# Four drains of GpSimd inside the block, behind its row stores and between its scatters

**Trace summary.** One profiled execution on the slowest core, in us unless ns is written; L12 is line 12 of the kernel. 1 busy time (PEld: TensorE's weight loads), 2 busy tenths in 40 slices (PEclk: granted clock), 3 DMA queues, 4 the chain that ended last, 5 costly groups with the idle time before them and its releaser, 6 DMA issues.

```text
span 534.6 us, 21344 instructions
## 1 busy us (share of the span) xinstructions
PE 504.9 (94%) x8178; PEld 424.8 (79%) x8178; DVE 431.4 (81%) x1255; ACT 318.0 (59%) x713; POOL 374.7 (70%) x828
## 2 busy tenths in 40 slices
PE   7999999999999999999999999999989899999991
PEld 2578787788788888888888888787778799999990
DVE  6788889988888888887888676788887888898971
ACT  2535465556556555566666665554588777777770
POOL 6467887777686877878778676775745777666663
PEclk8999999999999999999999999999999999999997
DMA  6835041021220202112021120200140343222110
GB/s 158 223 106 150 18 135 52 13 62 33 68 59 26 65 25 77 37 47 65 26 78 41 31 65 13 65 14 18 48 112 34 92 122 98 76 77 77 38 40 10
DMA packets 53427, 34.66 MB, mean 65 GB/s; under 512 B 6002, under 2 KB 50750, under 8 KB 53328
## 3 DMA queue, kind: packets, MB, share of 16 engines
q1 hardware_dynamic: 48432, 24.72, 17.6%
q0 software_dynamic: 4320, 8.53, 4.5%
q10 hardware_dynamic: 576, 0.05, 0.1%
HBM read 24.16 MB, written 9.59 MB: 63 GB/s over the span
## 4 chain that ended last, share of the span: by engine, by line
PE 75%; DVE 14%; issue 3%; POOL 3%; ACT 2%; DMA 1%; POOLq 0%; ACTq 0%; DVEq 0%
PE PS L1251 14%; PE PS L1219 9%; PE PS L1202 8%; PE PS L1232 8%; PE PS L1189 5%; PE PS L1456 5%; PE PS L1460 5%; PE PS L1278 5%; PE PS L1444 3%; PE PS L1437 3%; DVE nm L640 3%; DVE rinv L648 2%; PE PS L1210 2%; PE PS L1183 1%; PE PS L1426 1%
## 5 line engine op out<-in xcount | busy, mean ns | idle before, releaser
L1023 ACT ACTIVATE shared<-PS 104x768 f32<-104x768 f32 x128 | 103.6, 809 | 68.6 <-PE PS L1232 68.4
L640 DVE TENSOR_REDUCE nm<-PS 128x8 f32<-128x616 f32 x128 | 101.9, 796 | 29.9 <-PE PS L1202 22.2
L1219 PE MATMUL PS<-xT,kbd 32*104 32x128 f32 x1536 | 115.8, 282 | 0.0
L1202 PE MATMUL PS<-kbd,xT 32*128 32x308 f32 x512 | 100.8, 470 | 0.0
L535 POOL DMA_INDIRECT out<-res,tin x71 | 74.9, 1055 | 34.0 <-DVE res L895 19.2
L1219 PEld LDWEIGHTS PS<-xT,kbd 32*104 32x104 f32 x1536 | 89.1, 164 | 0.1
L499 POOL DMA_INDIRECT rows<-X,pos_i x64 | 66.4, 1037 | 21.5 <-issue 8.2
L648 DVE RECIPROCAL rinv<-PS 128x128 f32<-128x128 f32 x64 | 61.2, 957 | 20.0 <-PE PS L1251 19.0
L1232 PEld LDWEIGHTS PS<-moving,pairsel 128*104 128x104 bf16 x768 | 55.8, 127 | 14.9 <-issue 12.3
L1232 PE MATMUL PS<-moving,pairsel 128*104 128x128 bf16 x768 | 66.3, 222 | 0.0
L1189 PE MATMUL PS<-maskneg,identb 128*128 128x308 bf16 x256 | 54.5, 295 | 2.2 <-DVE nm L640 2.0
(11 more groups left out here) (224 smaller groups left out, 1052.5 us busy)
## 6 DMA issues: line engine op xcount, KB each, us to landing
ctxq<-in_ctx SPq DMA_DIRECT2D x32, 154.0 KB
tin<-rows SPq DMA_DIRECT2D x71, 66.0 KB, 2.0
X<-in_x SPq DMA_DIRECT2D x7, 512.0 KB, 6.8
ctxp<-in_ctx SPq DMA_DIRECT2D x16, 154.0 KB
ctxq<-in_ctx SPq DMA_DIRECT2D x16, 104.0 KB
ctxq<-in_ctx SPq DMA_DIRECT2D x16, 102.0 KB
out<-res,tin POOLq DMA_INDIRECT x71, 2.4
w2n<-in_ew SPq DMA_DIRECT2D x1, 1024.0 KB, 5.6
```

What stands on the lines that cost most here:

```text
L640: nc.vector.tensor_reduce(nm[:, b % 2, 2 * u * GH:2 * (u + 1) * GH].rearrange("p (g i) -> p g i", g=2), PS[:, 0:2, 0:GK].rearrange("p g (i ...
L1023: nc.scalar.activation(PT[:, b % 2, 2 * u:2 * u + 2, :], PS[0:CR, 2 + 2 * u:4 + 2 * u, 0:CH * P], ACT.Exp, scale=float(1.0 / np.sqrt(HD))) ...
L1202: ins = nc.tensor.matmul(PS[:, v, 0:GK].rearrange("p (i k) -> p i k", k=SK), xT[r, q % 2, j * P:(j + 1) * P], kbd[r, q % 2, j, :, 0:SK], s ...
L1219: nc.tensor.matmul(PS[0:CR, 2 + g, c * P:(c + 1) * P], kbd[r, q % 2, j].rearrange("p i k -> p (i k)")[:, c * CR:(c + 1) * CR], xT[r, q % 2 ...
```

**Old kernel.**

| | before |
|---|---|
| time, median of 3 runs | 536.08 us (535.29 to 537.5) |
| profiled execution, span | 534.6 us |
| TensorE matmul busy | 504.9 us (94%) |
| VectorE busy | 431.4 us (81%) |
| GpSimd busy | 374.7 us (70%) |
| ScalarE busy | 318.0 us (59%) |
| mean granted TensorE clock | 0.986 |
| q0, the queue of GpSimd's indirect DMAs | 4320 packets, 8.53 MB |

**Reference program.**

```python
x = x + tanh(g_xattn) * cross_attention(ctx, layernorm(x), ctx, mask)   # 16 heads of 8, 77 keys
h = layernorm(layernorm(x)) * ln_gamma + ln_beta                        # of the new x
shared = silu(h @ ternary(shared_w1).T) @ ternary(shared_w2).T
probs = softmax(h @ router_w.T)                                         # 8 experts
top_prob, top_idx = max(probs), argmax(probs)
routed = silu(h @ ternary(expert_w1[top_idx]).T) @ ternary(expert_w2[top_idx]).T * top_prob
x = x + tanh(g_ffn) * (shared + routed)
```

**Change tried.** GpSimd executes a drain, an instruction of its own queue, at four places inside the block: behind the last row store, and behind the scatters of pairs 13, 23 and 31. Scatters of pairs 0 and 1 stand ahead of the last eight row stores. The drain that ends the block stays.

```diff
+RETIRE_AFTER = (13, 23, 31)
...
             scatter(0)
             scatter(1)
             for b in range(B - 2 * QB, B):
                 store_rows(b)
+            nc.gpsimd.drain()
             for n in range(2, NT // 2):
                 scatter(n)
+                if n in RETIRE_AFTER:
+                    nc.gpsimd.drain()
```

**Estimate beforehand.** TensorE was taken to bound the kernel nearly to its end, and GpSimd's closing drain the last stretch. The sum was 536.1 - 6.0 = 530.1 us; predicted 530.2 us, range 529.3 to 536.4 us.

**Outcome.** The kernel now needs 0.91% less time.

The change took 532.39 us (530.39 to 533.43, 6 runs) against 535.77 us for the kernel before, run beside it. The ratio is 0.9909, 95% interval [0.9885, 0.9932]: 4.9 us faster, 3.6 to 6.2 us by the interval. It is not the ratio of the two medians, which lie 3.4 us apart: single executions of either kernel differ by 2 to 3 us. The profiled execution's span is 528.6 us against 534.6 us.

The account below looks back on a forecast made before the run.

Parts of the forecast that it names:

- The drain pays per DMA, and the new ones lie off the path: GpSimd's queue: drain cost goes with DMAs issued since the last; new drains' delays of about 4 us pass unseen.
- the least slack: GpSimd's first new drain, at 423.6 us where GpSimd is behind, was said to have least room for delay.
- About 55 ns each: GpSimd's closing drain: estimated price per DMA, 7.4 us / 135 DMAs issued and none drained before.
- that wait set the end: Block's end: closing drain ends about 527.4 us, so SyncE's wait for landed scatters, 528.4 us, sets the end.
- 6.0 us saved: Block's end: GpSimd's closing drain, lasting to 534.4 us, no longer outlasts SyncE's 528.4 us.
- The strongest way to miss: GpSimd's drains: closing one costs the same regardless, four new ones at 7.4 us each delay scatters; 537 us.

**Why the prediction was right, and where its sum was off.**

The prediction was 530.2 us, range 529.3 to 536.4 us, faster by over 0.5% at 0.72; the kernel takes 532.39 us, ratio 0.9909.

**The main cause, shown.** The kernel before ended with GpSimd's closing drain, 7.4 us past its last scatter and 6.0 us past the landing of the data. How long it lasts goes with the number of indirect DMAs issued since the last drain: with the data already landed, 16, 20, 24, 68 and 112 DMAs held it for 1.354, 1.681, 2.007, 5.620 and 9.213 us, 0.082 us each, and none at all for 34 ns. The change leaves 7 of 135 to the end, and the closing drain ends 1.45 us past the last scatter. Pauses at the same places without drains left it at 7.4 us and the time at 536.4 us, ratio 1.0. With the drain behind the row stores alone and 67 scatters behind it, it was 5.55 us, and 1.6 us were gained. All these DMAs move 128 rows each, so whether the price is one per DMA or one per row stays open.

**"The drain pays per DMA, and the new ones lie off the path": right.** The drain behind the row stores held GpSimd for 5.6 us, those behind pairs 13, 23 and 31 1.9 to 2.4 us each, and in the whole second stage one tile's normalisation waited for its load, by 0.6 us. TensorE's end came 100.2 us behind the last row store with the drains as without them. One step of this part was off: it is the last new drain that had the least slack, and not the first, as is told below. GpSimd needs 2 x 1.29 = 2.6 us for a pair that TensorE delivers every 3.4 us, so it can make up at most about 0.8 us per pair when it is late.

**"About 55 ns each": too low.** It is 82 ns. The estimate divided the old closing drain by all 135 DMAs, but by the line from 16 to 112 DMAs that drain's 7.4 us stand for some 90 only. The new drains were therefore half as dear again (5.6 us against the 3.7 us forecast for the first), and the closing one ended 1.45 us past the last scatter, not 0.4 us: 7 x 0.082 is 0.6 us, but the drain ended no sooner than SyncE's wait for the data, at 528.4 us. Since the forecast let that wait set the end, the closing drain's longer time cost nothing, which was luck as far as the estimate goes. The drain behind pair 31, 1.9 us where 0.9 us was forecast, did tell in the sum.

**"6.0 us saved": the term that was mis-sized.** It measured 4.9 us (3.6 to 6.2), and 5.0 us in the trace from TensorE's end to the span's (12.0 us before, 7.0 us after). The timed interval alone does not exclude 6.0 us; the trace shows where the missing 0.9 us went, to the drain behind pair 31. The forecast weighed only the first drain's slack, against slots that come free 12 pairs later. The last drain's slack is another one: four pairs are left behind it, GpSimd's next scatter starts 1.6 us late against TensorE's end, and 0.9 us of that remains: its last scatter ends 5.31 us behind TensorE instead of 4.37 us. Without that one drain the distance is 4.37 us again, the closing drain with 23 DMAs takes 2.1 us, and the ratio is 0.9909 as well, so this drain brings nothing that the runs resolve. A drain late in the block with everything before it (128 DMAs behind pair 31 alone) gave all of the gain back: the last scatter ended 10.2 us behind TensorE, ratio 1.0002.

**The strongest way to miss, a fixed cost per drain: ruled out** by the 34 ns of a second drain directly behind a first.

**The profile's own 6.0 us** agree with the forecast by chance: 1.0 us of them is TensorE ending earlier in that execution, and 0.9 us of this was there at the last row store already, ahead of the first new drain.

The Trainium skill, page "DMA: Bandwidth & Descriptors", section "SWDGE vs HWDGE vs iDMA", says that for a DMA issued from GpSimd its own cores compute the descriptors and append them to rings in SBUF, while SyncE's and ScalarE's come from hardware without software in the loop. The traces agree as far as they go: SyncE, with 71 tile loads among its DMAs, all landed by then, drains in 7 ns, and GpSimd pays by the count. That the 82 ns are spent on those rings, no run here shows.

**What to carry to other kernels.**

A kernel that issues many DMAs from GpSimd can end with a drain that pays for each of them behind the last store. Look at the DRAIN rows of the block's end against the engine's last instruction, and put drains where GpSimd has idle time and enough work behind it to catch up, not next to the end. A pause costs nothing as far as the engine can make it up behind it: here at most 0.8 us per pair, and some 0.6 us over the last 12 pairs when a drain of 112 DMAs stood ahead of them. To size such a change, compare the stretch from a common event (TensorE's last matmul) to the end, since whole spans of single executions differ by a microsecond or more for other reasons (TensorE's end by 3.6 us over the eight traces).

**What the runs showed that was not expected.**

The cost is linear to 112 DMAs, but 128 and 135 of them, never drained, held the drain for only 6.9 and 7.4 us past the last scatter, where the line gives 10.5 and 11.1 us. Some 44 DMAs seem to be settled earlier. GpSimd's timeline of the kernel before has one mark that may belong to it: its 114th DMA.

```profile
488.44 1.13 POOL L535 DMA_INDIRECT out<-res,tin  x1 [0.30 <-issue]
490.48 1.03 POOL L535 DMA_INDIRECT out<-res,tin  x1 [0.92 <-DVE res L895]
492.20 0.99 POOL L535 DMA_INDIRECT out<-res,tin  x1 [0.68 <-issue]
493.88 1.02 POOL L535 DMA_INDIRECT out<-res,tin  x1 [0.69 <-DVE res L895]
```

The second scatter of a pair otherwise follows after 0.30 us; here it took 0.68 us. The kernel with only the late drain shows the same 0.68 us at its 114th DMA, and the one with pauses but no drains 0.59 us, though there the profile names VectorE's result as what was waited for. In the kernels with a drain inside the block ahead of it, that DMA follows after 0.30 us. That something is settled in bulk at that count is an inference; it wasn't tried apart, nor were 128 or 135 DMAs drained behind a wait for their landing.

The closing drains last 7 ns on SyncE, 391 ns on VectorE, 667 ns on ScalarE, 1.5 us on TensorE's queue and 5.2 us on GpSimd in the kernel after. Most of that is the engine's own last work, as a drain starts on the queue while the engine is still busy: VectorE's, ScalarE's and TensorE's drains end within 0.1 us of their engine's last instruction, and only GpSimd's lasts on, by 1.45 us here and by 7.4 us in the kernel before. The Trainium skill, page "VectorE: DVE Perf Modes", section "The DRAIN you can't avoid", speaks of drains from the preamble and postamble of about 12 ns, constant, on all five engines. GpSimd's drain at the end of this block is of another kind, as it grows with the DMAs issued before it, and in the kernel before it was worth 1.1% of the time (6.0 of 536 us).
